# Tensors of the rounded float type begin at multiples of 512 bytes in SBUF

## What was changed

Every SBUF tensor of type F32R that is made by the helpers in `build`, `attend` and `feed_forward` is asked to begin at a multiple of 512 bytes; all others at a multiple of 32. `w_lo` lies right behind `w_hi`, whose size is a multiple of 512. The instructions and their order are not touched.

```diff
@@ build
         def sb(name, shape, dt=F32):
-            return whole.enter_context(nc.sbuf_tensor(name, shape, dt))
+            return whole.enter_context(nc.sbuf_tensor(name, shape, dt, align_bytes=512 if dt is F32R else 32))
...
-            w_hi = weights.enter_context(nc.sbuf_tensor("w_hi", [P, HC, QKV], F32R))
+            w_hi = weights.enter_context(nc.sbuf_tensor("w_hi", [P, HC, QKV], F32R, align_bytes=512))
             w_lo = weights.enter_context(nc.sbuf_tensor("w_lo", [P, HC, QKV], F32R))
@@ attend
         def sb(name, shape, dt=F32):
-            return ctx.enter_context(nc.sbuf_tensor(name, shape, dt))
+            return ctx.enter_context(nc.sbuf_tensor(name, shape, dt, align_bytes=512 if dt is F32R else 32))
```

## What the kernel has to compute

```python
def reference(x, cond, fside, ...):
    att = softmax(mlp(cond))                                   # 8 experts
    y = einsum('boi,bih->boh', einsum('bk,koi->boi', att, weight), x) + (att @ bias_k)[:, :, None]
    q, k, v = split(y @ w_qkv.T + b_qkv, 3)                    # 1024 -> 3 x 512
    attn = softmax(where(causal, einsum('bhfc,bhtc->bhft', k, q), -10000.0), axis=-2)
    x = x + einsum('bhft,bhfc->bhtc', attn, v) @ w_o.T + b_o
    conv = conv1d(x, conv_weight, taps=9, groups=4) + (cond @ c_weight.T + fside)[:, :, None]
    return x + scale * (conv @ (2.0 * kernel - 1.0))
```

## Baseline

| | before |
|---|---|
| median of 3 runs | 2583.86 us |
| span of the profiled execution | 2583.0 us |
| lowest to highest of the runs | 2583.74 to 2585.51 us |
| TensorE matmul (PE) busy | 2412.7 us, 93% |
| TensorE weight load (PEld) busy | 2130.5 us, 82% |
| VectorE (DVE) busy | 1819.6 us, 70% |
| ScalarE (ACT) busy | 362.8 us, 14% |
| GpSimd (POOL) busy | 576.3 us, 22% |

### Its profile

The page is one execution under the profiler, slowest core; times in us unless marked ns, Lnnn a source line. Parts: engine busy times, 40 slices in busy tenths (PEclk is TensorE's granted clock), DMA queues, the critical chain, the costliest instruction groups (busy, mean ns, idle before and its releaser), DMA issues. The chain is left out here.

```text
span 2583.0 us, 46649 instructions
## 1 busy us (share of the span) xinstructions
PE 2412.7 (93%) x17062; PEld 2130.5 (82%) x17062; DVE 1819.6 (70%) x3902; ACT 362.8 (14%) x556; POOL 576.3 (22%) x408
## 2 busy tenths in 40 slices
PE   7999999999999999999996898999899989989896
PEld 5999999999999999999995777777777777777775
DVE  4444545455454544545456999999999999999997
ACT  3111111011111111111111111111111111111111
POOL 1111112121111212111112222222222222232222
PEclk9999999999999999999997999999999999999999
DMA  6311111111111101111103454545454454545453
GB/s 193 105 36 48 37 45 43 39 55 37 45 41 41 50 32 55 37 45 41 42 17 112 141 174 152 174 149 171 151 168 156 164 162 158 168 152 174 151 166 92
DMA packets 174002, 259.58 MB, mean 100 GB/s; under 512 B 30532, under 2 KB 113476, under 8 KB 173636
## 3 DMA queue, kind: packets, MB, share of 16 engines
q1 hardware_dynamic: 173964, 259.07, 30.8%
HBM read 172.74 MB, written 86.25 MB: 100 GB/s over the span
## 5 line engine op out<-in xcount | busy, mean ns | idle before, releaser
L1124 DVE STREAM_TRANSPOSE conv_sum<-conv_ps 32x128 f32<-32x128 f32 x2048 | 639.9, 312 | 28.1
L808 PE MATMUL qkv_ps<-y_hi,w_hi 128*128 128x256 f32 x2048 | 577.7, 282 | 1.4 <-POOL y_lo L418 1.4
L808 PE MATMUL qkv_ps<-y_lo,w_hi 128*128 128x256 f32 x2048 | 571.8, 279 | 0.0
L808 PE MATMUL qkv_ps<-y_hi,w_lo 128*128 128x256 f32 x2048 | 571.3, 279 | 0.0
L1204 PE MATMUL ffn_ps<-signs,conv_hi 128*128 128x512 f32 x1024 | 430.5, 420 | 116.8 <-POOL conv_lo L1050 116.8
L1204 PE MATMUL ffn_ps<-signs,conv_lo 128*128 128x512 f32 x1024 | 423.6, 414 | 0.0
L808 PEld LDWEIGHTS qkv_ps<-y_hi,w_hi 128*128 128x128 f32 x2048 | 385.0, 188 | 5.1 <-POOL y_lo L418 1.6
L808 PEld LDWEIGHTS qkv_ps<-y_lo,w_hi 128*128 128x128 f32 x2048 | 385.0, 188 | 1.5
L808 PEld LDWEIGHTS qkv_ps<-y_hi,w_lo 128*128 128x128 f32 x2048 | 384.9, 188 | 0.0
L1204 PEld LDWEIGHTS ffn_ps<-signs,conv_hi 128*128 128x128 f32 x1024 | 205.9, 201 | 175.2 <-POOL conv_lo L1050 68.6
L418 POOL TENSOR_TENSOR y_lo<-y_sum,y_hi 128x512 fp32r<-128x512 f32 x128 | 162.2, 1289 | 650.0 <-ACT y_hi L483 650.0
(11 more groups left out here) (135 smaller groups left out, 3351.1 us busy)
## 6 DMA issues: line engine op xcount, KB each, us to landing
x_sb<-in_x_dram SPq DMA_DIRECT2D x64, 512.0 KB, 3.1
x_res<-in_x_dram SPq DMA_DIRECT2D x64, 512.0 KB, 4.6
x_d<-x SPq DMA_DIRECT2D x64, 512.0 KB, 3.1
win<-x_d SPq DMA_DIRECT2D x512, 64.0 KB, 2.8
x_res<-x_d SPq DMA_DIRECT2D x64, 512.0 KB, 5.2
out_dram<-result SPq DMA_DIRECT2D x64, 512.0 KB, 2.9
vals_d<-vals SPq DMA_DIRECT2D x64, 256.0 KB, 2.1
vals_in<-vals_d SPq DMA_DIRECT2D x64, 256.0 KB, 3.3
```

The costliest lines, as they stand in the source:

```text
L808: last = pe.matmul(qkv_ps[i % 2][:, half * 2 * P:(half + 1) * 2 * P], w[:, h, cols], y[:, slot, h, :], start=(n == 0), stop=(n == 3 * HC - 1))
L1124: last = nc.vector.transpose(conv_sum[there, :, 2 * half:2 * half + 2, here], sums[here, :, :, there])
```

## On the chip

Run time stayed within half a per cent, up by 0.34%.

The kernel with the change takes 2594.49 us (median of 7 runs, 2591.44 to 2596.96), against 2585.44 us before (7 runs, 2583.74 to 2587.60): a ratio of 1.0034, 95% interval 1.0023 to 1.0045. It is slower by 9 us. The instructions and their order on every engine are the same; only addresses differ.

A forecast was written before the change was run, and what follows sets the result against it. TensorE was taken to bound attention and VectorE feed-forward. From 2584 us, only L818's 10.4 us was taken off, with L808 and feed-forward unchanged, giving 2573 us, range 2500 to 2595; faster 0.45, within 0.2% 0.38, slower 0.17.

The forecast's parts named there:

- What bounds each stage: Attention: TensorE sets the end, 43.00 of 43.00 us busy; feed-forward: VectorE does, 17.35 of 18 us, and TensorE waits.
- L818 falls to L1175's pace, 10.4 us less: Attention, 512-column matmuls: aligned operands bring the feed-forward product's pace, 1536 x 6.8 ns = 10.4 us saved; called likeliest.
- L808 stays: Attention, 256-column matmuls: the pace of 116.7 ns is unchanged by the alignment, so no time is added or saved.
- the forecast's rival: Attention: operands that now start alike collide, L808 takes 120 ns, 20 us more, 2604 us; slower had chance 0.17.
- the strongest way to slower: Attention: operands starting alike collide, L808 takes L1188's 120 ns, 6144 x 3.3 = 20 us, 2604 us; slower 0.17.
- its own two terms: Attention: L818's gain of 1536 x 6.8 ns = 10.4 us and L808's loss of 6144 x 3.3 ns = 20 us.
- the best case of 2491 us: Attention: L808 and L818 both lose the larger cost per column, 10.1 ns for 256 columns, 93 us; faster had 0.45.
- The price of 120 ns for L808: Attention, in the slower case: L808 takes the 120 ns of L1188 in feed-forward, 6144 x 3.3 = 20 us more.
- The starts of the tensors: Before the change, from summed sizes: w 96 bytes past a multiple of 512, y 128, wo and vals 96, conv_hi 288.
- Feed-forward stays: Feed-forward half: VectorE sets its end, so its time does not change with the alignment.

## Review

### Why the prediction was wrong

The kernel became 9 us slower (ratio 1.0034, 1.0023 to 1.0045), where 10 us faster was forecast. The main cause: by aligning everything the change took away the 32 bytes between the starts of the two operands in attention, and operands that start alike make the 256-column matmuls of L808 slower (116.7 to 119.9 ns, x 6144 = +19.7 us) and the 512-column ones of L818 faster (233.1 to 228.1 ns, x 1536 = -7.7 us). Moving y alone in the kernel before, so that it starts as w does, with none of the four tensors at a multiple of 512, gave these paces and 2597.3 us against 2585.5, +11.8 us. Putting y alone 32 bytes away in the changed kernel took them back and gave 2582.3 us, 3.2 us under the kernel before. The two add to +8.6 of the measured +9.05 us.

Point by point:

- **What bounds each stage** was right. TensorE is busy 43.00 of 43.00 us in attention before and after, and the paces of L808 and L818 pass whole into the time: +12.0 us by the paces, +11.7 us in the trace. In feed-forward VectorE does, and with vals moved 32 bytes away from wo, which adds about 10 us to the matmuls of L1175 (the output projection), that half was only 2.4 us longer.
- **L818 falls to L1175's pace, 10.4 us less** was right in mechanism and nearly in size: L1175's operands began alike already, L818's came to, and the last 12 steps of its runs go at L1175's 226.7 ns. Since the first steps of a run stay longer, the mean fell from 233.1 to 228.1 ns, 7.7 us.
- **L808 stays** (its 256-column matmuls keep 116.7 ns) is the step that failed: L808 went to 119.9 ns, 19.7 us more, the 120 ns and 20 us of the forecast's rival. The prediction held the gain of L818 and the loss of L808 for alternatives, one likely and one the strongest way to slower; in every run they came together, as one effect of operands that start alike. Added up, its own two terms give 2584 - 10.4 + 20.3 = 2594 us. The paces before could have warned of it. From 256 to 512 columns lie 233.5-116.7 = 116.8 ns in attention, which leaves nothing for a cost per matmul (116.7-116.8), and 226.7-120.0 = 106.7 in feed-forward, which leaves 13.3 ns; the best case of 2491 us took the cheaper columns of the second without its cost per matmul. After the change the last steps of L818's and L808's runs go at 226.7 and 120.0 ns, which is that split.
- **The price of 120 ns for L808** was right partly by luck: the forecast took it from L1188, the convolution, whose operands were not alike. L1188's mean pace differs from place to place in a step (117 to 127 ns in the trace before), and over all places it stayed when the addresses changed (119.9 and 120.3). Why that mean is the pace of L808 with operands alike isn't shown.
- **The starts of the tensors** were worked out from a wrong origin: the program's first tensor begins 128 bytes past a multiple of 512. The differences, on which the comparison of L818 with L1175 hung, were right (32 between w and y, 0 between wo and vals).
- **Feed-forward stays** missed 3 to 5 us: two VectorE operations there became shorter (1127 to 1109 and 1121 to 1092 ns). The four executions with feed-forward's tensors where the change puts them, one with vals 32 bytes off among them, have 1106 to 1111 and 1088 to 1092 ns, the four with them where they were 1126 to 1129 and 1108 to 1121. So it goes with the placement; which address does it wasn't tried.
- The setup was 4.4 us longer in the profiled execution, with the clock at 0.73 instead of 0.86 from 40 to 65 us. In six other executions, of the experiments, the clock there was 0.80 to 0.86 and L808 begins between 53.4 and 57.3 us. The 57.3 is the one other kernel with all of attention's tensors where the change puts them, so whether the change has a part in it stays open.

How the chip comes to these paces isn't shown. The Trainium skill, "TensorE: Matmul & The Clock Gate", section "Step-by-step: what each phase is for", says that weights and moving data come through two read ports, and that loading the next weights takes no bandwidth from the running matmul. By that the placement of one operand against the other would change nothing; here it changes the pace by 2 to 3%, and the measurement decides. The same page, section "Back-to-back issue gap", puts an isolated matmul at its columns over 2.4 GHz plus 2.5 ns, an estimate of 109 and 216 ns for these sizes. The two lines of attention, which alternate weight loads and matmuls, did not come that low in any run: 116.7 and 226.7 ns were the least.

### What to carry to other kernels

Where TensorE sets the end, read the start-to-start pace of each matmul shape, split it into a cost per column and a cost per matmul, and price a change by both: what helps 512 columns can hurt 256. Of the placement of rounded operands it was the difference between the starts of the weights and the moving operand that counted, not a round address; moving one of the two by 32 bytes is a change of one pad that can be tried at once. From these paces alike is the better choice at 512 columns and 32 apart at 256; a kernel with both sizes, as here, is to be weighed by its counts. For a moving operand read in pieces at odd words (L1188) no such gain was seen.

### What the runs showed of the hardware

- Three pairs of mean paces for 256 and 512 columns of rounded operands at a granted clock of 1.00, by the difference of the starts: alike 119.9 and 228.1 ns; 32 apart 116.7 and 233.1; 128 apart 118.6 and 232.4. Alike was seen at two pairs of addresses, 128 at two, and 32 at two (a third, 288 apart, gave its pace too). Other products of 512 columns agree: 226.7 alike and 233.2 at 32 apart for the output projection, 228.7 at 192 apart and 226.7 alike for the multiplication by signs.
- Split, by the last 12 steps of a run (24 at 256 columns): alike 226.7-120.0 = 106.7 ns for 256 columns and 13.3 a matmul; 128 apart 232.9-118.6 = 114.3 and 4.3; 32 apart 233.3-116.7 = 116.6 and 0.1. L808 and L818 swap the roles of w and y, so the split also assumes that the roles don't matter.
- The means repeat to 0.2 ns at 256 columns and 0.5 at 512 over seven windows of attention.
- Two VectorE operations of feed-forward, 128 x 512 each, took 1106 to 1111 and 1088 to 1092 ns with that half's tensors aligned, 1126 to 1129 and 1108 to 1121 without, in four executions each.
